# Output rows moved ahead of the query and key halves in an attention layer's pipeline

## The diff under test

TensorE issues the output rows of batch t - 2 directly behind the values and ahead of the two halves. The first half now goes to bank_b and the second to bank_a, the bank that the output rows use; the second half waits for the residual of the same step to have read it. VectorE adds the residual of t - 2 in the same step, behind the second part of `biased_max`; reciprocals and the aggregate change places around it. The store moves one step earlier with it.

```diff
--- before.py
+++ after.py
@@ -271,8 +271,8 @@
                         sp.dma_start(prT[t.parity][BLK * j:BLK * j + BLK, i, :, :],
                                      blocks[t.parity][BLK * i:BLK * i + BLK, j, :, :]
                                      ).then_inc(blocks_moved[t.parity], 16)
-                if (t - 3).within(B):
-                    store(t - 3, halves)
+                if (t - 2).within(B):
+                    store(t - 2, halves)
                 b = t + (LEAD + 2)
                 if not odd and b.within(B):
                     if (t - 6).within(B):
@@ -299,7 +299,6 @@
 
             def drain(t):
                 if t.drained(B) == 0:
-                    store(t - 3)
                     store(t - 2)
                     store(t - 1)
                 store(t)
@@ -398,24 +397,6 @@
 
                         pe.wait_ge(v_saved, b.count(1))
                     values(b)
-                b = t + 3
-                if b.within(B):
-
-                    pe.wait_ge(hT_low, b.of_pair.count(1, 2))
-                    if (t - 3).within(B):
-
-                        pe.wait_ge(y_done, t.count(1, -2))
-                    elif (b - 1).within(B):
-
-                        pe.wait_ge(qk_saved, b.count(2, -1))
-                    qk_chunk(b, 0, bank_a)
-                b = t + 3
-                if b.within(B):
-                    if (b - 1).within(B):
-
-                        pe.wait_ge(qk_saved, b.count(2))
-                    qk_chunk(b, 1, bank_b)
-                u = t - 2
                 if u.within(B):
                     if not (u - 1).within(B):
 
@@ -423,8 +404,24 @@
 
                     pe.wait_ge(oT_low, u.count(1, 1))
 
-                    pe.wait_ge(qk_saved, (t + 3).count(2, 1))
+                    pe.wait_ge(qk_saved, (t + 3).count(2))
                     output_rows(u)
+                b = t + 3
+                if b.within(B):
+
+                    pe.wait_ge(hT_low, b.of_pair.count(1, 2))
+                    if (b - 1).within(B):
+
+                        pe.wait_ge(qk_saved, b.count(2, -1))
+                    qk_chunk(b, 0, bank_b)
+
+                    if u.within(B):
+
+                        pe.wait_ge(y_done, u.count(1, 1))
+                    elif (b - 1).within(B):
+
+                        pe.wait_ge(qk_saved, b.count(2))
+                    qk_chunk(b, 1, bank_a)
 
             def transpose_probabilities(t):
                 for r in range(R):
@@ -568,7 +565,7 @@
                     exponentials(b, (0, 1))
                 b = t + 3
                 if b.within(B):
-                    save_qk(b, 0, bank_a)
+                    save_qk(b, 0, bank_b)
                 if (t + AHEAD).within(B):
                     high_hT(t + AHEAD)
                 b = t + 1
@@ -576,7 +573,7 @@
                     exponentials(b, (2,))
                 b = t + 3
                 if b.within(B):
-                    save_qk(b, 1, bank_b)
+                    save_qk(b, 1, bank_a)
 
             def drain(t):
                 exponentials(t, (3,))
@@ -716,18 +713,17 @@
                     turn_blocks(t, 0)
                 if b.within(B):
                     statistics(b, halves)
-
-                    dve.wait_ge(stats_done, b.count(1, 1))
-                if (t - 3).within(B):
-                    residual(t - 3, halves)
-                if b.within(B):
-                    aggregate(b)
                 if t.within(B):
                     reciprocals(t, 1)
+                if b.within(B):
+
+                    dve.wait_ge(stats_done, b.count(1, 1))
                 if (t + 1).within(B):
                     bias_inputs(t + 1, 0)
                 if t.within(B):
                     live_rows_only(t, 1)
+                if b.within(B):
+                    aggregate(b)
                 if (t + 1).within(B):
                     biased_max(t + 1, 0)
                     bias_inputs(t + 1, 1)
@@ -737,6 +733,9 @@
                     turn_blocks(t, 1)
                 if (t + 1).within(B):
                     biased_max(t + 1, 1)
+                if (t - 2).within(B):
+                    residual(t - 2, halves)
+                if (t + 1).within(B):
                     live_first_half(t + 1)
                 b = t + AHEAD
                 if (t + 3).within(B) and b.within(B):
@@ -749,8 +748,6 @@
                                       pT_banks[1].rearrange("p c (i q) -> p c i q", i=Q)).then_inc(pT_saved[1], 1)
 
             def drain(t):
-                if t.drained(B) == 0:
-                    residual(t - 3, range(RING))
                 reciprocals(t, 1)
                 live_rows_only(t, 1)
                 if t.drained(B) == 0:
```

## The computation

```python
h = jnp.maximum(_layernorm(x, axis=-1), 0.0)
q, k, v = split_heads(h @ Wq.T), split_heads(h @ Wk.T), split_heads(h @ Wv.T)
a = jnp.einsum('bhnd,bhmd->bhnm', q, k) * scale + (adj + adj)[:, None]
a = jnp.where(jnp.any(a != 0, axis=-1, keepdims=True), a, -jnp.inf)
p = jax.nn.softmax(a, axis=-1)          # rows of NaN become 0
o = jnp.einsum('bhnm,bhmd->bhnd', p, v)
out = x + merge_heads(o) @ Wo.T
```

## Where the time went without the edit

| | before |
|---|---|
| time, median of 3 runs | 1788.86 us (1787.79 to 1798.75) |
| profiled execution, its time and span | 1790.27 us, 1788.5 us |
| PE (TensorE matmul) busy | 1753.8 us (98%) |
| DVE (VectorE) busy | 1454.5 us (81%) |
| ACT (ScalarE) busy | 1294.2 us (72%) |
| POOL (GpSimd) busy | 924.2 us (52%) |
| PE busy between 744 and 1016 us | 272.00 of 272.00 us, 2728 matmuls |
| chain of work that ended last, PE's share | 95% |

### Profiler output for the unedited kernel

How to read it: one execution, slowest core, us unless ns; L and a number is a source line. 1 busy time by engine, 2 the same in 40 slices (tenths; PEclk the granted TensorE clock), 3 DMA queues, 4 the chain that set the end, 5 groups by cost and what they waited for, 6 DMA issues and landing times.

```text
span 1788.5 us, 55463 instructions
## 1 busy us (share of the span) xinstructions
PE 1753.8 (98%) x17464; PEld 1538.2 (86%) x17464; DVE 1454.5 (81%) x5766; ACT 1294.2 (72%) x5259; POOL 924.2 (52%) x1029
## 2 busy tenths in 40 slices
PE   6999999999999999999999999999999999999996
PEld 5888888888888888888888888888888888888884
DVE  5888888888888888888888888888888888888765
ACT  3877777777777777777777777777777777777764
POOL 3655555555555555555555555555555555455431
PEclk9999999999999999999999999999999999999999
DMA  6455555555555555555555555555555555555430
GB/s 194 123 151 153 150 166 141 150 156 145 150 146 155 150 144 158 150 141 161 150 141 153 157 142 150 157 144 150 150 151 150 146 156 151 141 160 148 123 106 34
DMA packets 194754, 261.22 MB, mean 146 GB/s; under 512 B 55312, under 2 KB 71696, under 8 KB 194704
## 3 DMA queue, kind: packets, MB, share of 16 engines
q1 hardware_dynamic: 192592, 256.40, 51.3%
q10 hardware_dynamic: 2112, 4.19, 0.6%
HBM read 95.68 MB, written 33.68 MB: 72 GB/s over the span
## 4 chain that ended last, share of the span: by engine, by line
PE 95%; ACT 2%; DMA 1%; DVE 1%; POOL 1%; issue 0%; SPq 0%; DVEq 0%; POOLq 0%
PE bank_a L317 13%; PE bank_a L318 13%; PE bank_a L319 13%; PE bank_c L317 8%; PE quad L332 8%; PE bank_o L366 7%; PE bank_b L319 7%; PE bank_b L317 7%; PE bank_b L318 7%; PE bank_c L318 7%; PE bank_c L319 7%; DMA xs<-in_x 1%; ACT pr L499 1%; DMA row_stats<-moments 0%; ACT pr L531 0%; DVE a L691 0%
## 5 line engine op out<-in xcount | busy, mean ns | idle before, releaser
L822 POOL TENSOR_TENSOR pr<-pr,inv_live 128x512 f32<-128x512 f32 x384 | 461.1, 1215 | 801.8 <-DVE inv_live L662 801.8
L499 ACT ACTIVATE pr<-a,negmax 128x128 f32<-128x128 f32 x2048 | 798.4, 400 | 0.0
L691 DVE CUSTOM_DVE_ANT_0 a<-quad,adj 128x128 f32<-128x128 f32 x2048 | 448.0, 284 | 0.0
L675 DVE STREAM_TRANSPOSE blocks<-pr 128x1024 f32<-128x1024 f32 x250 | 311.1, 1244 | 137.4 <-POOL pr L822 112.5
L499 ACT ACTIVATION_READ_ACCUMULATOR pr<-a,negmax 128x1 f32 x2048 | 405.0, 198 | 0.0
L700 DVE TENSOR_REDUCE absmax<-a 128x8 f32<-128x1024 f32 x256 | 311.7, 1217 | 0.0
L525 ACT CAST o_hi<-bank_o 128x512 fp32r<-128x512 f32 x128 | 75.2, 587 | 299.4 <-PE bank_o L366 299.4
L317 PE MATMUL bank_c<-w_hi_v,h_hi 128*128 128x512 f32 x512 | 216.7, 423 | 0.0
L317 PE MATMUL bank_a<-w_hi_o,o_hi 128*128 128x512 f32 x512 | 204.1, 399 | 4.6 <-DVE o_lo L641 4.6
L318 PE MATMUL bank_c<-w_lo_v,h_hi 128*128 128x512 f32 x512 | 203.3, 397 | 0.0
L319 PE MATMUL bank_c<-w_hi_v,h_lo 128*128 128x512 f32 x512 | 202.7, 396 | 0.0
(11 more groups left out here) (72 smaller groups left out, 4303.4 us busy)
## 6 DMA issues: line engine op xcount, KB each, us to landing
prT<-blocks SPq DMA_DIRECT2D x2000, 64.0 KB, 2.0
xs<-in_x SPq DMA_DIRECT2D x64, 512.0 KB, 5.1
out<-xs SPq DMA_DIRECT2D x128, 256.0 KB, 2.2
xTs<-in_xT SPq DMA_DIRECT2D x63, 512.0 KB, 3.8
spread<-row_stats SPq DMA_DIRECT2D x63, 256.0 KB, 4.4
adjs<-in_adj SPq DMA_DIRECT2D x64, 128.0 KB, 3.6
pr<-in_L_gnn_Wq ACTq DMA_DIRECT2D x1, 1024.0 KB, 8.9
a<-in_L_gnn_Wk ACTq DMA_DIRECT2D x1, 1024.0 KB, 11.2
```

Of the source, the lines that this page charges most:

```text
L499: last = nc.scalar.activation(pr[:, i, :], a[:, i, :], ACT.Exp, bias=negmax[:, b.parity, i:i + 1], scale=-1.0, accum_out=sums[:, b.parity, ...
L675: nc.vector.transpose(blocks[b.parity][:, :, heads, :].rearrange("p j h q -> p h j q"), pr[:, heads, :].rearrange("p h (j m) -> p h j m", ...
L691: last = nc.vector.tensor_tensor_reduce(out=a[:, i, :], in0=quad[r][:, c, :], in1=adj2[:, b.parity, :], scale=-SCALE, scalar=3.0e38, op0=A ...
L822: nc.gpsimd.tensor_tensor(pr[:, heads, :], pr[:, heads, :], inv_live[:, b.parity, heads].unsqueeze(2).to_broadcast([P, KC, N]), ALU.mult). ...
```

## Measured

New time over old: 1.0456, so slower.

The kernel after takes 1872.4 us (median of 4 runs, 1870.86 to 1874.25) against 1789.24 us before (4 runs, 1787.79 to 1798.75): the ratio is 1.0456, with a 95% interval of 1.0433 to 1.0479. The profiled execution spans 1870.2 us, 81.7 us more than before.

What follows compares the result with a forecast made beforehand. TensorE was taken to bound the kernel, busy without a gap at 13.56 us a step; 0.77 + 0.2, about 1.0 us per pair over 63 pairs, added about 63 us, giving 1852 us, with 1830 to 1872 us 8 times in 10.

Steps and rivals of the forecast that it cites:

- The wait at the scores: TensorE, every second step: scores wait for the ScalarE copy of their pair's last half, 0.77 us per pair.
- the estimate for the signal: Within the wait at the scores: the ScalarE copy's signal to TensorE needs an estimated 0.1 us.
- The wait for o_lo: TensorE before the output rows, in steps not already waiting at the scores: rows ready at 5.2 us, TensorE at 5.0; 0.2 us.
- the drain: End of the kernel, after the loop: becomes shorter and gives back under 1 us.
- The residual on VectorE: VectorE in the loop: the residual now waits for the output rows, but its chain stays under the step's length.
- the chain behind the residual: From the residual through GpSimd and back: an estimated 12.9 us, under the step's 13.56 us.
- The way to the other side: Rival: copy hidden, short filling and draining waits vanish, 1777 us; chances: over 1% faster 0.02, within 1% 0.06.
- the short waits at the ends: Filling and draining steps: waits on o_lo, qk and h_lo, some 12 us together, vanish in the rival case.

## Review

### Why the prediction was right, and which term was too small

**The cause.** The change puts the query and key halves last in a step, so that the ScalarE copy of the last half stands right in front of what needs it. It makes TensorE, which was busy without a gap in the loop, wait twice per pair of steps: for the copy ahead of the scores, and for o_lo, the low part of the attention output that VectorE makes, ahead of the output rows. With both waits taken away and TensorE's and VectorE's new order kept, the kernel took 1786.67 us, against 1872.4 us with the change and 1789.24 us before it. In that kernel the first scores of a pair read the third chunk of queries and keys twice and so do not need the copy of the fourth, and ScalarE does the last four exponentials ahead of the copy.

**The wait at the scores: forecast 0.77 us per pair, measured 0.82.** In every second step the scores read the half computed immediately before them; before the change, 2.86 us of output rows stood between and covered the copy. The mechanism was right. That the size was so near is in part luck, as two misses nearly cancel. The prediction had the copy start 0.20 us after the scores could have started, and the scores follow 0.57 us after its start (0.47 for the copy, an estimated 0.1 for its signal); the trace has 0.11 and 0.71 us, so the estimate for the signal was too small by 0.14.

**The wait for o_lo: forecast 0.2 us per pair, measured 0.52. This is the term that was mis-sized.** The last four exponentials of a batch stand behind the same copy on ScalarE, and the reciprocals, the first eight biased heads and o_lo follow from them. The prediction had the output rows able to start 5.2 us after the halves end and TensorE ready at 5.0; in the step read above the trace has 5.37 and 5.00. Up to the reciprocals it took 2.27 us, as forecast. From there to o_lo's start VectorE took 2.28 us, against 2.05 before the change: the operation behind the reciprocal starts 0.44 us after it and not 0.28, and the aggregate, about 0.1 us, now stands between it and the biased heads. From o_lo's start to the output rows it took 0.82 us, and not the 0.69 of the instruction alone. Over the loop the wait holds TensorE 0.41 us on average. And it costs more than that: behind it the output rows hold TensorE 2.86 us in place of 2.75, a refill of 0.11 us that the prediction did not count. Making the four exponentials run ahead of the copy where no scores need it, and nothing else, took the time down by 30.5 us to 1841.91 us, which is 0.49 us per pair of steps.

**The sum.** Forecast was about 1.0 us per pair over 63 pairs, 63 us and 1852 us; measured are 1.38 us per pair and 83 us. The two waits, 0.82 and 0.52 us, make up all but 0.04 of the 1.38. Over 62.5 pairs it would be 86 us, 4 more than the spans differ. The ends account for that: the fourth scores start 2.8 us earlier than before the change (67.51 against 70.28 us), and some pairs at both ends take only 28.1 to 28.2 us, as the wait for o_lo is shorter there. Against this, the stretch from the start of the last scores to the end takes 33.7 us against 31.7 before, where the prediction had the drain shorter by up to 1 us. The time came out at 1872.4 us, 0.4 us above the upper end of the range of 1830 to 1872 us: the direction and both waits were foreseen, and the second was priced at less than half of what it costs.

**The two waits are coupled.** They are not a sum of independent costs: the wait at the scores delays TensorE in its step by enough that o_lo is in time there. With the transposed output issued ahead of the scores, the wait for the copy vanished (0.82 us), but o_lo then came late in both steps of a pair, and the kernel gained only 0.39 us per pair, at 1846.65 us. The prediction had that right when it counted the o_lo wait only in steps without a wait at the scores.

**The residual on VectorE: forecast as harmless, and it was.** VectorE's waits for the output rows grew from 14.6 to 92.9 us, which looks like a cost in the list of waits. With both of TensorE's waits taken away they were 109.1 us, and the kernel was as fast as before the change. The 12.9 us that the prediction estimated for the chain behind the residual were not measured apart.

**The way to the other side** (the copy hidden, and the short waits at the ends gone: 1777 us) did not come: 63 waits for the copy stand in the trace. Even with both waits of the loop taken away the kernel took 1786.67 us, so the short waits at the ends did not vanish as a whole.

### What to carry to other kernels

When the engine that bounds a loop has no gap, a new order of its work has next to nothing to gain in the loop and much to lose (here a pair of steps took 27.13 us before, 27.08 in the new order without the two waits, and 28.51 with them): ask of each group what consumes its result first, and keep other work of that engine between the two that is longer than the copy between them. Here 2.86 us of output rows covered a copy that costs 0.82 us when nothing stands in between. When one wait is removed, look at what it had been hiding, and price a wait on a matmul stream by the distance between starts, which also holds the signal and the refill, and not by the duration of the instruction waited for.

### What the runs showed of the hardware

VectorE's h_lo operation (two SBUF inputs, 128x512) took 0.68 us before and 0.97 us on average after, for the same shape; GpSimd's normalising multiplies went the other way, from 1215 to 1046 ns each. The groups of instructions of the kernel before:

```profile
L822 POOL TENSOR_TENSOR pr<-pr,inv_live 128x512 f32<-128x512 f32 x384 | 461.1, 1215 | 801.8 <-DVE inv_live L662 801.8
...
L634 DVE SCALAR_TENSOR_TENSOR h_lo<-xTs,h_hi 128x512 fp32r<-128x512 f32 x126 | 85.9, 682 | 9.9 <-ACT h_hi L544 9.9
```

and of the kernel after:

```profile
L819 POOL TENSOR_TENSOR pr<-pr,inv_live 128x512 f32<-128x512 f32 x384 | 396.2, 1046 | 950.1 <-DVE inv_live L659 950.1
...
L631 DVE SCALAR_TENSOR_TENSOR h_lo<-xTs,h_hi 128x512 fp32r<-128x512 f32 x126 | 122.3, 971 | 72.0 <-ACT h_hi L541 72.0
```

Both engines work on SBUF at that moment: after the change, two GpSimd multiplies ran from 905.03 to 907.07 us and h_lo from 906.59 to 907.62. Before, h_lo ran from 908.32 to 909.00 inside a pair of multiplies that took 2.58 us, not 2.04. The Trainium skill, "SBUF — State Buffer", section "SBUF: two separate sides", describes the port pair that VectorE and GpSimd share as an exclusive lock, held for a whole instruction by whichever starts first, where the VectorE instruction has two SBUF inputs and the GpSimd instruction reads SBUF, as these two do. The trace agrees in kind: only one of the two is slow, and which one changes with the order. That this lock is the reason was not tested apart. It cost the kernel nothing: with both waits away h_lo took 0.999 us and the kernel 1786.67 us.
